# Three routing segments instead of two, a written order of scatters, and an earlier sixth batch

## The diff under test

Routing gets three segments (five, two and one batch), each with its own rank unit, counts and semaphores. GpSimd's scatters follow a list. The coefficients of batch 6 move between its scatters, as do those of batch 7. On TensorE batch 5's transposes and router move from CHAIN into LAST_BATCH, and ScalarE and DVE read them there; ScalarE makes batch 6's rows ahead of g0.

```diff
@@ -35,9 +35,12 @@
 REGION = TOK + P
 ROUTE_CONSTS = 5
 
-SEGMENT_BATCHES = (5, 8)
-SEGMENTS = [(0, SEGMENT_BATCHES[0] * ST), (SEGMENT_BATCHES[0] * ST, NT - SEGMENT_BATCHES[0] * ST)]
+SEGMENT_BATCHES = (5, 7, 8)
+SEGMENTS = [(first * ST, (end - first) * ST) for first, end in zip((0,) + SEGMENT_BATCHES, SEGMENT_BATCHES)]
 HALVES = [[range(t0, t0 + nt // 2), range(t0 + nt // 2, t0 + nt)] for t0, nt in SEGMENTS]
+
+SCATTERS = [("first", 0, 0), ("first", 0, 1), ("second", 0, 0), ("second", 0, 1), ("first", 1, 0), ("first", 1, 1), ("second", 1, 0),
+            ("first", 2, 0), ("first", 2, 1), ("second", 1, 1), ("second", 2, 0), ("second", 2, 1)]
 
 CHUNKS = 8
 MISC = 2
...
@@ -67,15 +70,15 @@
 
 
 
-LAST_BATCH = [("fill", 0), ("o3", 6), ("fill", 1), ("rank", 0), ("fill", 2), ("f_out0", 6), ("fill", 3), ("f_out1", 6), ("o0", 7), ("o1", 7),
-              ("g0", 0), ("g2", 0), ("o2", 7), ("o3", 7)]
-CHAIN = [("g1", 0), ("f_h", 5), ("f_out0", 7), ("f_out1", 7), ("g3", 0), ("f_router", 5), ("f_h", 6), ("f_router", 6), ("f_h", 7), ("d0", 0),
-         ("f_router", 7), ("d1", 0), ("g0", 1), ("rank", 1), ("g1", 1), ("g2", 1), ("g3", 1), ("visits", 0), ("d0", 1), ("g0", 2), ("d1", 1),
+LAST_BATCH = [("fill", 0), ("o3", 6), ("fill", 1), ("rank", 0), ("fill", 2), ("f_h", 5), ("f_out0", 6), ("fill", 3), ("f_out1", 6), ("f_router", 5),
+              ("o0", 7), ("o1", 7), ("g0", 0), ("g2", 0), ("o2", 7), ("o3", 7)]
+CHAIN = [("g1", 0), ("f_h", 6), ("f_out0", 7), ("f_out1", 7), ("g3", 0), ("f_router", 6), ("f_h", 7), ("d0", 0), ("rank", 1), ("f_router", 7),
+         ("d1", 0), ("g0", 1), ("rank", 2), ("g1", 1), ("g2", 1), ("g3", 1), ("visits", 0), ("d0", 1), ("g0", 2), ("d1", 1),
          ("g1", 2), ("g2", 2), ("g3", 2), ("d0", 2), ("d1", 2)]
 
 
 DVE_CHAIN = [("o2", 7), ("o3", 7), ("f_out0", 7), ("f_out1", 7), ("g2", 0)] + CHAIN[4:]
-ACT_CHAIN = [("g0", 0), ("g1", 0), ("f_h", 5), ("h", 6), ("f_h", 6), ("h", 7), ("f_h", 7)] + CHAIN[9:]
+ACT_CHAIN = [("h", 6), ("g0", 0), ("g1", 0), ("f_h", 6), ("h", 7), ("f_h", 7)] + CHAIN[7:]
 
 LAST_UNITS = [("g0", 3), ("g1", 3), ("g2", 3), ("g3", 3), ("d0", 3), ("d1", 3)]
 
...
@@ -447,8 +449,8 @@
                     nc.vector.tensor_copy(counts[0][:, 0:E], found[:, nt, :])
                     first = expert_region[:, 0:E]
                 else:
-                    nc.vector.tensor_tensor(counts[1][:, 0:E], counts[0][:, 0:E], found[:, nt, :], ALU.add)
-                    link(nc.vector.tensor_tensor(region_begun[:, :], counts[0][:, 0:E], expert_region[:, 0:E], ALU.add))
+                    nc.vector.tensor_tensor(counts[s][:, 0:E], counts[s - 1][:, 0:E], found[:, nt, :], ALU.add)
+                    link(nc.vector.tensor_tensor(region_begun[:, :], counts[s - 1][:, 0:E], expert_region[:, 0:E], ALU.add))
                     first = region_begun[:, :]
                 nc.vector.tensor_tensor(rank(nt), found[:, 0:nt, :], first.unsqueeze(1).to_broadcast([P, nt, E]), ALU.add).then_inc(misc_read[m], 1)
                 read(dve, "rank", s)
...
@@ -546,34 +548,33 @@
             def first(s, half):
 
                 for t in HALVES[s][half]:
+                    if t == HALVES[0][1][2]:
+                        layernorm_2(B - 2)
                     sort(t, 0, first_out[s][half])
 
-            def second(s, half, between=None):
+            def second(s, half, number):
 
                 tiles = HALVES[s][half]
                 pool.wait_ge(first_out[s][half], 16 * len(tiles))
                 at = slice(tiles[0], tiles[-1] + 1)
                 nc.gpsimd.tensor_copy(h_all[:, at, D:D + 1].bitcast(U32), pair_number[:, 1, at].unsqueeze(2)).then_inc(numbered, 1)
-                pool.wait_ge(numbered, 2 + 2 * s + half)
+                pool.wait_ge(numbered, number)
                 for t in tiles:
-                    if t == tiles[-1] and between is not None:
-                        layernorm_2(between)
+                    if t == HALVES[0][1][1]:
+                        layernorm_2(B - 1)
                     sort(t, 1, second_out)
 
-            pool.wait_ge(pos_done, 1)
             pool.wait_ge(numbered, 1)
-            pool.wait_ge(h_ready, SEGMENT_BATCHES[0])
-            for half in range(2):
-                first(0, half)
-            layernorm_2(B - 2)
-            second(0, 0, B - 1)
-            second(0, 1)
-            pool.wait_ge(h_ready, B)
-            pool.wait_ge(pos_done, 2)
-            for half in range(2):
-                first(1, half)
-            for half in range(2):
-                second(1, half)
+            number = 1
+            for which, s, half in SCATTERS:
+                if which == "first":
+                    if half == 0:
+                        pool.wait_ge(h_ready, SEGMENT_BATCHES[s])
+                        pool.wait_ge(pos_done, s + 1)
+                    first(s, half)
+                else:
+                    number += 1
+                    second(s, half, number)
 
         def pool_experts(pool):
 
...
@@ -616,11 +617,13 @@
                     normalise_heads(B - 1)
                 if (name, at) == ("f_router", B - 2):
                     largest(SEGMENTS[1][0], NT - ST)
+                    choose(1)
                 if (name, at) == ("f_router", B - 1):
                     largest(NT - ST, NT)
-                    choose(1)
-                if (name, at) == ("rank", 1):
-                    place(1)
+                    choose(2)
+                if name == "rank":
+                    place(at)
+                if (name, at) == ("rank", 2):
                     visits()
                 if name == "visits":
                     words()
...
@@ -1098,6 +1101,7 @@
             less_max(B - 1, FIRST_ORDER[4])
             misc_read_of("f_out1", B - 2)
             less_max(B - 1, FIRST_ORDER[5])
+            misc_read_of("f_router", B - 3)
             misc_read_of("o0", B - 1)
             less_max(B - 1, FIRST_ORDER[6])
             misc_read_of("o1", B - 1)
...
@@ -1207,6 +1211,8 @@
                     normalise_2(B - 3)
                 if n > 0:
                     take_exp(B - 1, FIRST_ORDER[n - 1])
+                if n == 4:
+                    evacuate("f_h", B - 3)
             take_exp(B - 1, FIRST_ORDER[PAIR_SLOTS - 1])
             act_experts(act, normalise_2, evacuate)
 
```

More of the change, by code:

```diff
@@ L275, in program @@
         small = lambda names, dt=F32: [sb(name, [P, E + 1], dt) for name in names]
-        counts = small(("counts0", "counts1"))
+        counts = small(("counts0", "counts1", "counts2"))
         ones_f, visits_of, visits_end, visits_from, visit_base, begun, past = small(
@@ L379, in program @@
         visits_made = sem("visits_made")
-        first_out = [[sem(f"first_out{s}{half}") for half in range(2)] for s in range(2)]
+        first_out = [[sem(f"first_out{s}{half}") for half in range(2)] for s in range(len(SEGMENTS))]
         second_out = sem("second_out")
@@ L415, in strict_order @@
                 nc.vector.tensor_scalar(before[:, :], row_iota[:, :], row_number[:, 0:1], None, ALU.is_gt).then_inc(before_done, 1)
-                nc.vector.memset(counts[0][:, E:E + 1], 0.0)
-                link(nc.vector.memset(counts[1][:, E:E + 1], float(P * WORDS)))
+                link(nc.vector.memset(counts[-1][:, E:E + 1], float(P * WORDS)))
             def largest(t0, t1):
@@ L461, in visits @@
             def visits():
-                total = counts[1]
+                total = counts[-1]
                 nc.vector.tensor_tensor(clear_at[:, :], total[:, 0:E], expert_region[:, 0:E], ALU.add).then_inc(clear_ready, 1)
@@ L514, in sp_experts @@
             tiles = {}
-            for s in range(2):
+            for s in range(len(SEGMENTS)):
                 for half in range(2):
```

## The computation

```python
# x, ctx: (8, 256, 256); 16 heads of 16; 16 experts of width 128, top 2
q, k, v = layernorm(x) @ Wq.T + bq, ctx @ Wk.T + bk, ctx @ Wv.T + bv
scores = abs(einsum("bhsd,bhtd->bhst", fft(q), fft(k))) / 4
x = x + (softmax(scores) @ v) @ Wo.T + bo
h = layernorm(x).reshape(2048, 256)
score, idx = top_k(h @ router_w.T + router_bias, 2)
combine = zeros(2048, 16).at[rows, idx].add(softmax(score))
out = sum over e of combine[:, e] * ((silu(h @ gate[e]) * (h @ up[e])) @ down[e])
return x + out + (silu(h @ sh_gate.T) * (h @ sh_up.T)) @ sh_down.T
```

## The kernel as it stood

| what | value |
|---|---|
| time, median of 3 (lowest, highest) | 366.66 us (365.31, 366.85) |
| the profiled execution: time, span | 363.71 us, 361.9 us |
| TensorE busy, mean granted clock | 315.1 us (87%), 0.964 |
| DVE, ScalarE, GpSimd busy | 250.2, 214.3, 194.0 us |
| scatters of h (32) | 34.2 us busy, first at 203.0, last at 252.3 us |
| expert visits | from 257.77 us |

### Profiler output for the unedited kernel

The page is one execution under the profiler, slowest core; times in us unless marked ns, Lnnn a source line. Parts: engine busy times, 40 slices in busy tenths (PEclk is TensorE's granted clock), DMA queues, the critical chain, the costliest instruction groups (busy, mean ns, idle before and its releaser), DMA issues.

```text
span 361.9 us, 6981 instructions
## 1 busy us (share of the span) xinstructions
PE 315.1 (87%) x2241; PEld 211.0 (58%) x2241; DVE 250.2 (69%) x553; ACT 214.3 (59%) x378; POOL 194.0 (54%) x201
## 2 busy tenths in 40 slices
PE   3789989998999999998888599898899999999840
PEld 2445555655656655655455345654688888887430
DVE  1498889999997988988899776462243434344197
ACT  2426888898797888886776864211255555554300
POOL 3543757366566483566354787757055656566300
PEclk9899999999999999999898699999999999999995
DMA  6803653641745327209332122257444545441296
GB/s 192 268 1 134 199 165 132 196 155 34 232 147 168 106 111 234 117 32 321 117 119 76 74 92 77 95 202 246 118 145 147 166 141 158 141 143 58 69 382 246
DMA packets 37314, 53.87 MB, mean 149 GB/s; under 512 B 7450, under 2 KB 30109, under 8 KB 35232
## 3 DMA queue, kind: packets, MB, share of 16 engines
q1 hardware_dynamic: 33488, 44.77, 37.7%
q0 software_dynamic: 3792, 8.66, 6.9%
HBM read 40.16 MB, written 15.21 MB: 153 GB/s over the span
## 4 chain that ended last, share of the span: by engine, by line
PE 55%; DVE 19%; ACT 11%; issue 7%; POOL 4%; DMA 2%; SPq 1%; DVEq 0%; POOLq 0%; ACTq 0%
PE ps L1225 15%; PE ps L705 11%; PE ps L1343 6%; PE ps L726 6%; PE ps L1258 5%; DVE neg_max L958 4%; ACT z L1116 4%; PE ps L1370 4%; POOL sorted_rows L543 3%; PE ps L694 3%; ACT z L1125 2%; DVE o_norm L976 2%; DVE z L947 2%; DVE w_gu L641 2%; DVE x L610 2%
## 5 line engine op out<-in xcount | busy, mean ns | idle before, releaser
L958 DVE TENSOR_REDUCE neg_max<-ps 128x4 f32<-128x1024 f32 x64 | 77.2, 1212 | 12.7 <-PE ps L1358 4.0
L889 POOL TENSOR_TENSOR z<-z,all_max 128x1024 f32<-128x1024 f32 x22 | 54.8, 2490 | 55.1 <-ACT z L1116 55.0
L1116 ACT ACTIVATE z<-ps 128x1024 f32<-128x1024 f32 x60 | 61.3, 1021 | 22.1 <-PE ps L1343 20.7
L1343 PE MATMUL ps<-q_t,k_head 32*128 32x256 f32 x448 | 64.4, 405 | 6.5 <-ACT z L1116 4.4
L1125 ACT ACTIVATE z<-z 128x1024 f32<-128x1024 f32 x60 | 63.2, 1054 | 7.7 <-DVE z L947 5.0
L583 POOL DMA_INDIRECT y_dram<-xn,ids x47 | 46.2, 984 | 39.9 <-issue 28.9
L1370 PE MATMUL ps<-k_head,q_t 32*128 32x512 f32 x224 | 64.1, 648 | 0.0
L1343 PEld LDWEIGHTS ps<-q_t,k_head 32*128 32x128 f32 x448 | 38.9, 186 | 27.7 <-ACT z L1116 15.2
L705 PE MATMUL ps<-w_gu,xn_t 128*128 x188 | 48.5, 380 | 0.0
L947 DVE TENSOR_TENSOR z<-z,all_max 128x1024 f32<-128x1024 f32 x38 | 47.1, 1241 | 1.3 <-DMA all_max<-max_dram 0.7
L593 DVE TENSOR_TENSOR k_t<-ps,k_t 128x128 f32<-128x128 f32 x47 | 13.7, 291 | 45.6 <-ACT k_t L660 45.6
(11 more groups left out here) (141 smaller groups left out, 512.3 us busy)
## 6 DMA issues: line engine op xcount, KB each, us to landing
all_max<-max_dram SPq DMA_DIRECT2D x16, 1024.0 KB, 4.8
ctx_t<-sorted_rows SPq DMA_DIRECT2D x47, 136.0 KB, 2.3
w_gu<-y_dram SPq DMA_DIRECT2D x8, 512.0 KB, 6.6
sorted_rows<-clear_tile SPq DMA_DIRECT2D x17, 136.0 KB, 2.2
x<-in_x SPq DMA_DIRECT2D x8, 256.0 KB, 5.9
ctx_t<-in_ctx_t SPq DMA_DIRECT2D x8, 256.0 KB, 5.2
w_gu<-in_gate SPq DMA_DIRECT2D x4, 512.0 KB, 6.4
w_gu<-in_up SPq DMA_DIRECT2D x4, 512.0 KB, 7.7
```

The lines of the kernel that those rows point to most:

```text
L889: nc.gpsimd.tensor_tensor(z_tile(b, u, kt), z_tile(b, u, kt), all_max[:, u // 2, u % 2, :], ALU.add).then_inc(less_max_done[1], 1)
L958: nc.vector.tensor_reduce(neg_max[:, g, 8 * hp:8 * hp + 8].rearrange("p (j t) -> p j t", t=ST)[:, :, t], src.rearrange("p r (m k) -> p (r ...
L1116: nc.scalar.activation(z_tile(b, u, kt), ps_slot[SLOT_AT["t", b, i] % SCORE_SLOTS].rearrange("p r n -> p (r n)"), ACT.Abs).then_inc(abs_do ...
L1343: last = nc.tensor.matmul(dst[:, r, m * S:m * S + S], k_head[at, b % QK, m, g, kt * P:kt * P + P], q_t[at, b % QK, g, :], start=True, stop ...
```

## On the chip

The edit cost 1.2% of the run time.

The changed kernel takes 368.97 us (median of 4 executions, 368.36 to 371.8); the kernel before, on the same chip, 365.99 us (364.44 to 366.85). The ratio is 1.0121, 95% interval 1.0078 to 1.0163, so it is slower by 1.2%: 0.0121 x 366 = 4.4 us (2.9 to 6.0). The medians alone differ by 3.0 us, which is inside that interval. The profiled execution took 369.38 us, with a span of 367.5 us and a mean granted clock of 0.954; in the other three the mean clock was 0.968 to 0.972, so what a trace says of the clock is said of one execution. The two traces lie 5.7 us apart, more than the medians, because that of before was one of its kernel's shortest executions (363.71 us).

What follows compares the result with a forecast made beforehand. TensorE's queue, held by the last batch's late coefficients, was to end near 257.0 + 2.7 + 0.4 = 260.1 us, starting the experts 2.4 us later: 366.7 + 2.4 = 369.1 us; with a clock allowance 369.3 us, range 366.4 to 372.0.

Steps and rivals of the forecast that it cites:

- Scatters that end earlier can give back at most 0.8 us, unless TensorE's queue gets shorter: Start of the experts: they waited on a row load, but TensorE ended its own queue only some 0.8 us before.
- The sixth batch's transposes cost nothing in the 2.27 us gap: TensorE, idle time ahead of the 205.69 us row: the moved transposes, 0.6 us, fall into it at no cost.
- Its router unit makes the last head output about 1 us later: TensorE: the sixth batch's router unit (1 us) and its bank's read come before the last o units, delaying the output.
- The coefficients start near 228.6 us instead of 225.87: GpSimd: the last batch's layernorm coefficients stand behind sixteen scatters, before fourteen; two scatters and a copy add about 2.7 us.
- TensorE idles 3 to 4 us ahead of the last batch's transposes: TensorE: these transposes move from 228.70 to near 231.4 us; the work taken out ahead can't fill the gap.
- The third ranking unit adds 0.4 us: TensorE's queue ahead of the experts: the added segment's rank unit lengthens it by 0.4 us.
- The experts start 2.4 us later, and a little more if the idle time lowers the clock: Start of the experts: TensorE's queue ends near 260.1 us, past the row loads (near 257.5), so later than 257.77.
- the coefficients aren't what the last batch waits for: Way to a faster kernel: with a shorter TensorE queue and earlier scatter end, 365.4 us; chance of faster 0.15.

## Looking back

### Why the prediction was right, and where it was too small

The main cause: the change put the last batch's layernorm coefficients, four tiny GpSimd operations, two scatters and one copy further back in GpSimd's queue. With that place alone put back (segments, scatter order and sixth batch as changed) the kernel took 366.02 us, a ratio of 1.0001 to the kernel before; with that place alone moved in the kernel before it took 373.09 us, ratio 1.0218. The changed kernel has 368.97 us, ratio 1.0121.

The same move is dearer in the kernel before, 8.0 us (6.7 to 9.3) against 4.4 (2.9 to 6.0). Of these 3.6 us the traces show 3.0: TensorE lost 2.0 us more at the low clock (4.5 against 2.5), the changed kernel no longer waits 0.8 us for a row load, and its last transposes come 0.3 us earlier after the ranking unit. With only the sixth batch's transposes and router put back to their old place the changed kernel took 368.6 us, ratio 1.0038 (0.9997 to 1.008). By that ratio a part of the loss could hang on those units as well; the traces (expert rows 62.7 and 62.9 us after the ranking unit) show no such part.

- "Scatters that end earlier can give back at most 0.8 us, unless TensorE's queue gets shorter": right. In the changed kernel the experts start directly behind TensorE's queue, at 263.54 us, and no row load is waited for. Nor did the scatters end earlier there. The second segment's row numbers stand behind the held batch on TensorE, and the last scatter started 1.6 us later than before (254.93 against 252.30 us, less the 1.0 us by which the two traces are shifted). Where they did end earlier, by 2.1 us with the coefficients put back, the kernel was no faster within its interval.
- "The sixth batch's transposes cost nothing in the 2.27 us gap": right. They ran from 204.28 us, the gap behind them shrank to 1.28 us, and the output unit that follows came 6.0 us after the first segment's ranking unit, before 6.1.
- "Its router unit makes the last head output about 1 us later": 1.1 us after taking off the shift. The direction holds; the size rests on a pair of traces, as the same stretch, from the ranking unit to this output, is 18.5, 18.6 and 19.3 us in three kernels without the router unit there and 19.0, 19.2 and 19.6 us in three with it.
- "The coefficients start near 228.6 us instead of 225.87": 230.06 in the trace, 229.0 with the shift taken off. The wait behind two scatters and a copy was sized well (2.76 us from the end of the fourteenth scatter); some 0.4 us came on top, as that scatter ended later. All 32 scatters stand in GpSimd's row, most of them 0.96 us busy and 1.27 from start to start, and the coefficients waited behind them. DMAs to computed rows are issued from GpSimd, as the Trainium skill says (DMA: Bandwidth & Descriptors, section Issuing engine by pattern), and the trace agrees.
- "TensorE idles 3 to 4 us ahead of the last batch's transposes": 4.88 us, somewhat more.
- "The third ranking unit adds 0.4 us": about 0.1 us. From a ranking unit's first matmul to the first of the next unit it is 0.25 us and 0.08 us in the changed kernel, and 0.23 us for the one unit before.
- "The experts start 2.4 us later, and a little more if the idle time lowers the clock": this is the step that was too small. The start moved by 4.8 us (5.8 less the shift). The term mis-sized is the clock, which the sum gave some 0.2 us. Behind the 4.88 us of idle time TensorE ran at 1.2 GHz (granted clock 0.51 from 233 to 238 us), and three units lost 0.46 (transposes), 1.73 (the down unit, 3.62 us against 1.89) and 0.33 us (router): 2.5 us, as much as the whole forecast. The rest of the 4.8 us is the transposes' 3.2 us less the 0.8 us of the row wait, close to the 2.4 us that the prediction had without the clock. The timed runs speak for the clock as well: in the kernel before the move would cost, without the clock, the 2.7 us by which the idle time grew, and the interval begins at 6.7. In the changed kernel it would cost 2.4 us; the interval begins at 2.9, but the medians differ by only 3.0, so how much of the 2.5 us the other executions lost is less sure. The Trainium skill describes such a loss (TensorE: Matmul & The Clock Gate, section HAM oscillation — how this bites in real kernels): a wait between two groups of matmuls, there for a DMA, can drop the clock, and the next group then starts at half of it. The changed kernel's trace agrees. In the kernel with a down unit moved ahead of the last transposes the wait was 3.35 us, yet the first unit behind it ran at full clock (0.63 us) and only the later ones at half; there the measurement decides. A wait of 2.13 us left the clock at 1.00.

The total is 4.4 us by the ratio (2.9 to 6.0), 3.0 by the medians. The forecast, 2.6 us with its allowance for the clock, was short of both. That 368.97 us lies so near the forecast 369.3 owes something to the medians: that of before was 366.66 us when the forecast was made and 365.99 us beside the changed kernel.

The way to a faster kernel that the forecast named, "the coefficients aren't what the last batch waits for", didn't come true. With the coefficients back behind fourteen scatters, the changed kernel showed no gain over before either (ratio 1.0001, 0.9964 to 1.0038). Its trace has the experts 0.9 us earlier after the ranking unit (57.3 against 58.1 us), about the row wait that vanished. That is one pair of traces, and the timed runs don't confirm it.

### What to carry to other kernels

On an engine that works in order, look at what stands ahead of its smallest operations: here four coefficient operations, 1.6 us in all, decided when TensorE could go on, and two DMA issues and a copy ahead of them cost 1.2% of the kernel. When scatters are cut into finer segments, first ask whether it is their end that is waited for; here TensorE's own queue ended within 0.8 us of the row load that followed them, and the third segment brought nothing that could be measured. And price a new idle stretch of TensorE twice, once for the idle time and once for the units behind it at half clock. Partly filling it may bring nothing: with a 1.97 us unit put into the 4.88 us the kernel took 368.73 us against 368.97.

### What was not expected of the hardware

The half clock outlasted the idle time by a long way, and differently in each kernel. In the kernel before with its coefficients two scatters later, TensorE idled 3.23 us, then ran without a pause at 0.50 to 0.53 of full clock for 9.2 us (234.0 to 243.2) and lost 4.5 us. In the changed kernel it idled 4.88 us, was back at 1.00 by 238 us and lost 2.5. With the sixth batch's units put back it idled 3.28 us and lost 2.7 (0.45, 1.73 and 0.49 in transposes, down and router unit). With a down unit moved into the gap it idled 3.35 us, did its first unit at full clock (0.63 us), fell a little later, and lost 3.1. With the coefficients put back it idled 2.13 us, the clock stayed at 1.00 from 231.1 to 236 us and the down unit took 1.89 us. So the longer idle time wasn't the dearer one: 3.23 and 3.28 us lie side by side, and cost 4.5 and 2.7. Each is a single trace, so it may as well be the execution as the kernel that differs. What decides it stays open.
